# First attention: the mask of the first pass added on TensorE, and one maximum instruction for three heads

### What is the reference?

```python
x = x + _L0_xattn_ref(_layernorm(x), ctx, ctx, mask_BxSxS2_ik1, w_q, b_q, w_k, b_k, w_v, b_v, w_o, b_o)
...
# in _L0_xattn_ref, with 16 heads of 16 columns:
scores = jnp.einsum('bhqd,bhkd->bhqk', Q, K) / jnp.sqrt(jnp.float32(D_K))
scores = jnp.where(mask[:, None, :, :] == 0, NEG_INF, scores)   # NEG_INF = -1e30, mask of int32
attn = jax.nn.softmax(scores, axis=-1)
context = jnp.einsum('bhqk,bhkd->bhqd', attn, V)
```

### Which lines change?

In the first attention GpSimd writes the converted mask (0 or -1e30) into a buffer of its own in bf16 instead of over the loaded one. TensorE opens each first-pass unit with one product of the bf16 identity and the mask tile, repeated over the unit's heads by a stride of zero, and adds the score products onto it. VectorE takes the maxima of all heads of the unit with one `tensor_reduce`. The second attention is as before.

```diff
-        M1 = raw1[:] if exact_mask else raw1[:].bitcast(F32)
+        M1 = raw1 if exact_mask else sb("M1", [P, 2, TPB, SK], BF16)
...
                 e.wait_ge(raw_loaded[k], 48 * (b + 1))
+                if n >= 2:
+                    e.wait_ge(s1_ready, NU1 * (n - 1))
                 e.tensor_scalar(M1[:, k], raw1[:, k], 0.0, NEG, ALU.is_equal, ALU.mult).then_inc(mask1_ready, 1)
...
+                if not exact_mask:
+                    if v == 0:
+                        e.wait_ge(mask1_ready, n + 1)
+                    e.matmul(S1[:, v % 2, 0:len(heads) * SK].rearrange("p (h s) -> p h s", s=SK), ident_b[:],
+                             M1[:, k, t, :].unsqueeze(1).to_broadcast([P, len(heads), SK]), start=True, stop=False,
+                             skip_group_check=True)
                 for i, h in enumerate(heads):
                     mm = e.matmul(S1[:, v % 2, i * SK:(i + 1) * SK], QS[0:ROWS, k, h, t * P:(t + 1) * P],
-                                  K[0:ROWS, b % 2, h, :], start=(i == 0), stop=True, skip_group_check=True)
+                                  K[0:ROWS, b % 2, h, :], start=(exact_mask and i == 0), stop=True,
+                                  skip_group_check=True)
...
                 heads = range(HPU * u, min(H, HPU * (u + 1)))
+                if not exact_mask:
+                    e.tensor_reduce(rmax[:, k, t, heads.start:heads.stop],
+                                    S1[:, v % 2, 0:len(heads) * SK].rearrange("p (h s) -> p h s", s=SK), AX.X, ALU.max
+                                    ).then_inc(max_done, 1)
+                    return
                 for i, h in enumerate(heads):
                     s = S1[:, v % 2, i * SK:(i + 1) * SK]
                     mx = e.tensor_tensor_reduce(s, s, M1[:, k, t, :], 1.0, -3e38, ALU.add, ALU.max,
                                                 rmax[:, k, t, h:h + 1])
```

More of the change, by code:

```diff
@@ L847, in maxima @@
                 if v == 0:
-                    e.wait_ge(raw_loaded[k], 48 * (b + 1)) if exact_mask else e.wait_ge(mask1_ready, n + 1)
+                    if exact_mask:
+                            e.wait_ge(raw_loaded[k], 48 * (b + 1))
                     if n >= 2:
```

### What does the profiler show before the change?

The page is one execution under the profiler, slowest core; times in us unless marked ns, Lnnn a source line. Parts: engine busy times, 40 slices in busy tenths (PEclk is TensorE's granted clock), DMA queues, the critical chain, the costliest instruction groups (busy, mean ns, idle before and its releaser), DMA issues. The chain is left out here.

```text
span 1637.8 us, 27212 instructions
## 1 busy us (share of the span) xinstructions
PE 1332.7 (81%) x7471; PEld 940.6 (57%) x7499; DVE 1030.3 (63%) x3820; ACT 602.8 (37%) x1125; POOL 469.7 (29%) x443
## 2 busy tenths in 40 slices
PE   4716898889664699999999631799999976999998
PEld 2403344443554588888888520345545445999997
DVE  6638566762448655555555364766666438999996
ACT  0602455555410532323322160244444434444442
POOL 1022224321103244455444302102333211222231
PEclk8866999999758799999999855699999998999999
DMA  6287432310281233333233439523232000000000
GB/s 196 92 167 153 96 83 74 92 31 2 72 297 52 77 51 51 51 51 48 49 50 51 90 122 176 84 62 83 57 82 59 2 1 4 17 17 17 17 17 20
DMA packets 121277, 115.26 MB, mean 70 GB/s; under 512 B 24852, under 2 KB 111804, under 8 KB 121180
## 3 DMA queue, kind: packets, MB, share of 16 engines
q1 hardware_dynamic: 107356, 95.20, 22.9%
q0 software_dynamic: 13824, 18.88, 7.1%
HBM read 75.86 MB, written 37.39 MB: 69 GB/s over the span
## 5 line engine op out<-in xcount | busy, mean ns | idle before, releaser
L854 DVE CUSTOM_DVE_ANT_0 a_S<-a_S,a_raw 128x154 f32<-128x154 f32 x1024 | 293.2, 348 | 189.4 <-PE a_S L673 152.6
L827 ACT ACTIVATE a_E<-a_S 128x512 f32<-128x512 f32 x320 | 190.9, 598 | 188.1 <-PE a_S L704 162.8
L673 PE MATMUL a_S<-a_K,a_QS 96*128 96x154 bf16 x1024 | 140.7, 249 | 95.0 <-DMA a_QS<-query_parts 64.1
L673 PEld LDWEIGHTS a_S<-a_K,a_QS 96*128 96x128 bf16 x1024 | 83.9, 103 | 168.5 <-issue 93.9
L1431 POOL DMA_INDIRECT acc_dram<-e_y,e_row_out x72 | 114.0, 1583 | 164.2 <-DVE e_y L1566 154.9
L854 DVE DVE_READ_ACCUMULATOR2_ANT a_rmax<- 128x1 f32 x1024 | 143.2, 140 | 0.0
L697 PE MATMUL a_S<-a_M,a_identm 128*128 128x512 f32 (+1 forms) x365 | 137.0, 433 | 0.4 <-ACT a_E L827 0.2
L1494 PE MATMUL e_yp<-m_W,e_hidT 128*128 x576 | 136.4, 380 | 0.9 <-ACT e_hidT L1529 0.8
L629 POOL TENSOR_TENSOR a_o<-a_o,a_bo 128x1024 f32<-128x1024 f32 x14 | 33.0, 2354 | 327.4 <-ACT a_o L804 327.4
L1475 PE MATMUL e_h<-e_W1high,e_xgT 128*128 x288 | 109.2, 420 | 2.9 <-DVE e_xgT L1552 2.9
L1494 PEld LDWEIGHTS e_yp<-m_W,e_hidT 128*128 128x128 f32 x576 | 103.8, 190 | 12.5 <-issue 1.3
(11 more groups left out here) (267 smaller groups left out, 2754.9 us busy)
## 6 DMA issues: line engine op xcount, KB each, us to landing
a_QS<-query_parts SPq DMA_DIRECT2D x288, 64.0 KB, 2.4
query_parts<-q_parts SPq DMA_DIRECT2D x16, 768.0 KB, 3.7
a_QS<-query_parts SPq DMA_DIRECT2D x24, 256.0 KB, 12.2
a_raw<-in_mask SPq DMA_DIRECT2D x16, 308.0 KB
X<-in_x SPq DMA_DIRECT2D x4, 1024.0 KB, 11.7
W<-in_w1T SPq DMA_DIRECT2D x8, 512.0 KB, 7.6
xn_dram<-r_xn SPq DMA_DIRECT2D x8, 512.0 KB, 3.2
m_W<-in_w2T SPq DMA_DIRECT2D x8, 512.0 KB
```

Of the source, the lines that this page charges most:

```text
L673: mm = e.matmul(S1[:, v % 2, i * SK:(i + 1) * SK], QS[0:ROWS, k, h, t * P:(t + 1) * P], K[0:ROWS, b % 2, h, :], start=(i == 0), stop=True, ...
L827: e.activation(E[:, g % 2, j + 1, :], S2[:, u % 2, :], ACT.Exp).then_inc(exp_done, 1)
L854: mx = e.tensor_tensor_reduce(s, s, M1[:, k, t, :], 1.0, -3e38, ALU.add, ALU.max, rmax[:, k, t, h:h + 1])
```

### What were the times without the change?

| | before |
|---|---|
| time, median of 3 runs | 1640.99 us (1640.82 to 1641.31) |
| time of the profiled execution | 1639.75 us |
| its span | 1637.8 us |
| PE busy in the span | 1332.7 us (81%) |
| DVE (VectorE) busy | 1030.3 us (63%) |
| ACT (ScalarE) busy | 602.8 us (37%) |
| POOL (GpSimd) busy | 469.7 us (29%) |

### What happened to the run time?

The edit hardly moved the run time (+0.42%).

The changed kernel took 1646.5 us (median of 9 runs, 1643.4 to 1651.92), the kernel before 1640.82 us beside it: ratio 1.0042, 95% interval 1.0028 to 1.0057. A second set of 10 runs gave 1643.71 against 1639.98 us, ratio 1.0030 (1.0015 to 1.0046). The change makes the kernel slower by some 0.3 to 0.4%.

The account below looks back on a forecast made before the run. The prediction took TensorE as the closer bound of the first attention's steady part, with VectorE pacing it in places. Blocks at +9 us and the start at -4 us summed to +5 us, 1646 us; range 1631 to 1659 us.

Parts of the forecast that it names:

- TensorE is the closer bound, VectorE paces it where units lie close together: First attention, steady part: TensorE busy 30.67 of 35 us, VectorE 24.50; a three-head unit's maxima take VectorE 0.83 us.
- An identity product of 462 columns costs 0.21 us, 4.4 us a block: First-pass units on TensorE: one added product each, twenty units of three heads and four of one per block.
- TensorE's idle time, some 4.1 us a block, takes part of it in: Steady block of 33.3 us: idle time absorbs some added products; waits in the context and output steps stay.
- A block grows by 1 to 2 us, over seven blocks some 9 us: First attention's blocks: added TensorE work exceeds the idle time absorbed, costing 7 to 14 us in all.
- VectorE falls to 14 us of a block: First attention: one reduction of 0.6 us per unit replaces three instructions; VectorE, at some 14 of 33 us, stops pacing.
- The start gives 4 us: First attention, 117 to 150 us, 29 units paced by VectorE, TensorE at half clock: 4 us off through an earlier clock.
- The sum, +5 us: Whole kernel: +9 us from the blocks and -4 us from the start, giving 1646 us.
- The strongest way to the other side: First attention: products vanish in TensorE's idle time, start gains 6 us, about 1633 us; chance of faster 0.25.

### Why was the prediction right, and which of its terms were off?

The main cause of the measured outcome: in the steady part of the first attention TensorE sets the time. The change gives it 3.80 us more busy time per block of 512 tokens and takes only 2.55 us of waiting from it, so a block takes 35.12 us instead of 33.87 us. Six blocks cost 6.9 us in this way; what comes ahead of them (the run-up from the first mask's conversion to the first copy of maxima, and the first block) gives back 4.1 us in one trace and 3.4 us in another. In those traces the attention takes 2.8 and 3.4 us longer.

- *TensorE is the closer bound, VectorE paces it where units lie close together.* Right, and shown from four sides by the steady block: 33.87 us before, 32.26 us with the single reduction but without identity products, 36.19 us with the products but VectorE's old three instructions, 35.12 us with both. Relieving VectorE alone is worth 1.61 us; the products alone cost 2.32 us. The parts do not add up (0.71 against 1.25 us): with the products in place TensorE is busy more of the block, its products wait 0.4 us for maxima instead of 0.8, and the relief is worth only 1.07 us.
- *An identity product of 462 columns costs 0.21 us, 4.4 us a block.* The distance to the next start is 0.20 us, and the block's busy time grew by 3.80 us; the term was 0.6 us too large. The Trainium skill ("TensorE: Matmul & The Clock Gate", section "Back-to-back issue gap") gives N / 2.4 + 2.5 ns for the gap of an isolated product at the full clock, an estimate of 195 ns for 462 columns; the trace agrees, although the products here run in a stream, for which the section gives a shorter spacing at large N.
- *TensorE's idle time, some 4.1 us a block, takes part of it in.* Right in size: it was 3.78 us, and 2.55 us of it went. The reason given was wrong in part. The prediction let the waits in the context and output steps stay, as not being for maxima; but the products' wait for maxima was only 0.8 us of a block, and most of what went was the output step's wait for the normalised context, which VectorE computes too (1.6 us before, 0.9 us with either half of the change alone, 0.2 us with both). Nor is TensorE full in the changed kernel: with every identity product issued twice, the block took 38.22 us, and 0.56 of the second product's 3.66 us still came out of idle time.
- *A block grows by 1 to 2 us, over seven blocks some 9 us.* It grew by 1.25 us, but five blocks grew so, one by 0.65 us only, and the first became shorter: 6.9 us. This term was 2 us too large.
- *VectorE falls to 14 us of a block.* It fell to 18.23 us. The reductions alone are 14.0 us (20 of 0.636 us and 4 of 0.316 us); the prediction's figure leaves no room for the other work of VectorE there, 4.2 us. Nothing hung on it, because VectorE did not pace any more. The Trainium skill ("VectorE: DVE Perf Modes", section "The perf-mode tier table") has a tensor reduction at the base rate only; here 308 columns more cost 320 ns, and no run tried another form.
- *The start gives 4 us: at half clock the longer product eats the gain, but TensorE may get its clock earlier.* The run-up gave 2.5 us, and that is the change's: with the old way in the start alone put back it took 25.77 us against 25.75 us before, with the new way 23.23, 23.24 and 24.36 us. The reason given fits the runs: at a mean granted clock of 0.50 from 117 to 150 us the run-up took 22.60 us with the single reduction alone and 30.85 us with the identity products alone. With both, the mean granted clock was 0.76; what the clock by itself is worth there was not tried. The rest of the 4 us came from the first block, 1.6 or 0.9 us in two traces, and is not shown to be the start's: with the old way in the start the first block still took 31.51 us, against 32.51 us before. And it can turn over: with the new way in the start alone TensorE waited 4.8 us there for a load of queries (2.6 us before), its granted clock fell to 0.52 for 5 us, the block took 35.61 us, and the kernel 1644.62 us against 1639.86 us before.
- *The sum, +5 us.* The measured difference of the medians was 5.7 us, and 3.7 us in a second set. That the prediction's 1646 us met the measured 1646.5 us so closely is in part luck, for it agrees better than its parts: 6.9 - 4.1 is 2.8 us, the attention's part. What the medians show beyond it was not pinned to the change. The stages behind the attention, whose code is the same, took 1201.5 and 1208.8 us in two traces of the one changed kernel, so a single trace can't settle 2 us there; one trace of the kernel before is also too few to say whether its start of the attention at 119.1 us (119.9 to 120.9 us in the others) is chance.
- *The strongest way to the other side: the products vanish in the idle time.* It needed all 3.78 us of the idle time to go; 1.23 us stayed, and with VectorE relieved but no products to fill the gaps 2.35 us.

### What carries over to other kernels?

Before work is moved from an engine that paces in places to one that is nearly full, add up both over one period of the loop: the gain is at most the fuller engine's idle time, of which the move took 2.55 of 3.78 us here, and the price is the distance between starts, not an instruction's length. Try the relief without the price: the same reduction with the mask left out of the first pass's maxima took 1629.34 us against 1639.86 us, 10.5 us less where the change as made cost 4 to 6. (A maximum over all tokens, masked ones too, is a larger shift that cancels in the softmax, unless a row's tokens are all masked or the masked scores lie so far above the others that every exponential left vanishes; no run here shows such inputs.) Compare periods of a loop, of which four in a row repeated to 0.01 us here, rather than whole times, in which stages of unchanged code moved by 7 us.

### What did the hardware show that was not expected?

Taking a busy engine's work away gave less than its price: without the identity products TensorE was busy 3.98 us less in a block, and the block was only 2.86 us shorter. And a wait of TensorE can cost more than its length: after a stretch with 1.54 us of work in 5 us, the next 5 us ran at a granted clock of 0.52. The same stretch of work can be followed by either: near the end of the attention, after 2.87 us of work in 5 us, the next 5 us had a granted clock of 1.00 in the kernel before and in the changed one, and of 0.70 and 0.67 in the kernels with the new way in the start alone and in the steady part alone, which took 1.0 and 2.2 us longer there.
